# Turning block 1's x on TensorE and turning v by DMA in eight pieces a chunk

## The edit

Block 1's x is turned by TensorE too (`xt` and `xte` take the block as an argument, and `hturn(1, ...)` goes). `vt` turns v with eight DMA transposes of 128x128 a chunk, straight into `vtm`; `vtr` keeps only the three taps of the short convolution, four tiles to a bank in two calls a chunk; `ev` and the unit matrix in `sdiag` go. `mx1` reads two heads a call. The fixed lists of calls of all engines and the choice of PSUM banks are laid out anew around this.

```diff
-            def xt(q4, bank):
+            def xt(b, q4, bank):
+
                 pe.wait_ge(s_consts, 80)
-                pe.wait_ge(s_xn, 2)
-                bk = ps.take(pe, ("xt", q4), bank).bitcast(BF16)
+                pe.wait_ge(s_xn, 2 * b + 2)
+                bk = ps.take(pe, ("xt", b, q4), bank).bitcast(BF16)
                 for g in range(4 * q4, 4 * q4 + 4):
                     for i in range(2):
                         mm = e.transpose(bk[:, 256 * (g % 4) + 128 * i:256 * (g % 4) + 128 * (i + 1)],
...
 
-            def vtr(n, h, bank):
+            def vtr(n, p, bank):
+
                 b, c = divmod(n, 2)
                 fm_done(pe, "v", b)
                 pe.wait_ge(s_vh, b + 1)
                 pe.wait_ge(s_sdiag, 1)
-                bk = ps.take(pe, ("vtr", n, h), bank)
-                for i in range(2):
-                    m = 2 * h + i
-                    lo, hi_ = 256 * i + 128, 256 * (i + 1)
-                    e.matmul(bk[:, 256 * i:hi_].rearrange("p (r t) -> p r t", r=2), vv[b % 2][:, m, 4 + 128 * c:132 + 128 * c],
-                             sdv[:, 0:3 * m + 2:3 * m + 1, :], start=True, stop=False, skip_group_check=True)
-                    e.matmul(bk[:, lo:hi_], vv[b % 2][:, m, 3 + 128 * c:131 + 128 * c],
-                             sdv[:, 3 * m + 2, :], start=False, stop=False, skip_group_check=True)
-                    mm = e.matmul(bk[:, lo:hi_], vv[b % 2][:, m, 2 + 128 * c:130 + 128 * c],
-                                  sdv[:, 3 * m + 3, :], start=False, stop=True, skip_group_check=True)
+                bk = ps.take(pe, ("vtr", n, p), bank)
+                for m in range(4 * p, 4 * p + 4):
+                    for j in range(3):
+                        mm = e.matmul(bk[:, 128 * (m % 4):128 * (m % 4 + 1)], vv[b % 2][:, m, 4 - j + 128 * c:132 - j + 128 * c],
+                                      sdv[:, 3 * m + j, :], start=(j == 0), stop=(j == 2), skip_group_check=True)
                 mm.then_inc(s_vtr, 1)
 
             def spec(n, nm, half, bank):
                 if nm == "c":
                     pe.wait_ge(s_eb, n + 1)
                 else:
-                    pe.wait_ge(s_ev, 4 * n + 4)
+                    pe.wait_ge(s_v[n % 2], 128 * (n // 2 + 1))
                 bk = ps.take(pe, ("spec", n, nm, half), bank)
                 src = eb if nm == "c" else vtm[n % 3]
                 mat = {"a": "fa", "c": "f64"}[nm]
...
             def y(n, p, bank):
-                pe.wait_ge(s_ev, 4 * n + 4)
+                pe.wait_ge(s_v[n % 2], 128 * (n // 2 + 1))
                 pe.wait_ge(*ps.read("fin", n))
                 if n:
...
 
-            def xte(q4):
-
-                q.wait_ge(s_xt, q4 + 1)
-                q.wait_ge(*last_cast(0))
-                q.copy(hb[0][:, 1024 * q4:1024 * (q4 + 1)], ps.view("xt", q4).bitcast(BF16)).then_inc(ps.free("xt", q4), 1)
+            def xte(b, q4):
+
+                q.wait_ge(s_xt, 2 * b + q4 + 1)
+                q.wait_ge(*last_cast(b))
+                q.copy(hb[b][:, 1024 * q4:1024 * (q4 + 1)], ps.view("xt", b, q4).bitcast(BF16)).then_inc(ps.free("xt", b, q4), 1)
...
-            def mx1(n, h):
-                if h == 3:
+            def mx1(n, p):
+                v.wait_ge(s_vtr, 2 * n + p + 1)
+                v.wait_ge(s_m0a, 3 * n + 2 + p)
+                if p:
                     v.wait_ge(s_m0v, n + 1)
-                else:
-                    v.wait_ge(s_m0a, 3 * n + h + 1)
-                m = m01[h][:].rearrange("p (i t) -> p i t", i=2)
-                e.scalar_tensor_tensor(m, ps.view("vtr", n, h).rearrange("p (i r t) -> p i r t", i=2, r=2)[:, :, 1, :],
-                                       mixes(n)[:, h, 1:2], m, ALU.mult, ALU.add).then_inc(ps.free("vtr", n, h), 1)
+                for h in (2 * p, 2 * p + 1):
+                    last = e.scalar_tensor_tensor(m01[h][:], inPs(ps.view("vtr", n, p), h), mixes(n)[:, h, 1:2], m01[h][:],
+                                                  ALU.mult, ALU.add)
+                last.then_inc(ps.free("vtr", n, p), 1)
 
             def ebs(n):
...
+                        a.wait_ge(s_vtr, 4 * (b - 1))
+                        for n in (2 * b - 4, 2 * b - 3):
+                            a.wait_ge(s_v[n % 2], 128 * (n // 2 + 1))
                     out = vv[b % 2][:, tiles, 4:260]
                     src = bk.rearrange("p (m t) -> p m t", m=2)
...
 
-            def ev(n, h):
-                a.wait_ge(s_vtr, 4 * n + h + 1)
-                a.wait_ge(s_vz, 1)
-                if n >= 2:
-                    a.wait_ge(s_eb, n - 1)
-                if n >= 3:
-                    a.wait_ge(s_xf_mm, 4 * (n - 3) + 2)
-                    a.wait_ge(s_y, 2 * (n - 2))
-                    for half in range(2):
-                        a.wait_ge(*ps.read("lg", n - 3, half))
-                src = ps.view("vtr", n, h).rearrange("p (i r t) -> p i r t", i=2, r=2)
-                e.copy(head(vtm[n % 3], h).rearrange("p (i t) -> p i t", i=2), src[:, :, 0, :]).then_inc(s_ev, 1)
-
...
             def hturn(b, i):
                 d.wait_ge(s_xn, 2 * b + i + 1)
-                if b == 1:
-                    d.wait_ge(*last_cast(1))
-                else:
-                    for k in KINDS:
-                        d.wait_ge(s_proj[k], 4 * (b - 1))
-                    d.wait_ge(s_gmm, b - 1)
+                for k in KINDS:
+                    d.wait_ge(s_proj[k], 4 * (b - 1))
+                d.wait_ge(s_gmm, b - 1)
                 e.dma_start(hb[b % 2].rearrange("p (g t) -> p g t", g=8)[:, :, 128 * i:128 * (i + 1)], xn[i],
                             transpose=True).then_inc(s_h[2 * (b % 2) + i], 16)
+
+            def vt(n):
+                b, c = divmod(n, 2)
+                fm_done(d, "v", b)
+                if n < 3:
+                    for k in W1T:
+                        d.wait_ge(*last_cast(k))
+                if n >= 2:
+                    d.wait_ge(s_v[n % 2], 128 * (n // 2))
+                    d.wait_ge(s_eb, n - 1)
+                if n >= 3:
+                    d.wait_ge(s_xf_mm, 4 * (n - 3) + 2)
+                    d.wait_ge(s_y, 2 * (n - 2))
+                    for half in range(2):
+                        d.wait_ge(*ps.read("lg", n - 3, half))
+                for m in range(8):
+                    e.dma_start(vtm[n % 3][:, 128 * m:128 * (m + 1)], vv[b % 2][:, m, 4 + 128 * c:132 + 128 * c],
+                                transpose=True).then_inc(s_v[n % 2], 16)
 
             def kt(n):
                 b, c = divmod(n, 2)
```

In SyncE's list, about the start and one block of the middle:

```diff
...
-            ld(24); ld(25); ld(26); ld(27); ld(28); ld(29); ld(30); ld(31); ld(32); ld(33); ld(34); ld(35); xld(2)
-            xld(3); ld(36); ld(37); ld(38); ld(39); ld(40); ld(41); ld(42); ld(43); ld(44); ld(45); ld(46); ld(47)
-            hturn(1, 0); hturn(1, 1); ld(48); ld(49); ld(50); ld(51); ld(52); ld(53); ld(54); ld(55); xld(4); xld(5)
...
+            ld(24); ld(25); ld(26); ld(27); ld(28); ld(29); ld(30); ld(31); ld(32); ld(33); ld(34); xld(3); xld(2)
+            ld(35); ld(36); ld(37); ld(38); ld(39); ld(40); ld(41); ld(42); ld(43); ld(44); ld(45); ld(46); ld(47)
...
+            kt(4); vt(6); vt(7); bld(0); wost(3); kt(5); hturn(5, 0); hturn(5, 1); xld(12); xld(13); vt(8); kt(6)
```

More of the change, by code:

```diff
@@ L320, in build_nc @@
         s_cast = [sem("stage%d_cast" % i) for i in range(15)]
+        s_v = [sem("v%d_turned" % i) for i in range(2)]
         s_x = [sem("x%d_landed" % i) for i in range(2)]
@@ new lines, in _ @@
+            proj("k", 1, 1, 0, 6); sqmm("k", 0, 0, 7); proj("q", 0, 0, 0, 5); proj("k", 1, 1, 1); proj("q", 0, 0, 1)
+            proj("k", 1, 1, 2); sqmm("k", 0, 1, 0); proj("q", 0, 0, 2); proj("k", 1, 1, 3); proj("q", 0, 0, 3)
+            proj("q", 0, 1, 0, 4); proj("k", 1, 2, 0, 3); conv64("k", 1, 0, 2, 1); proj("q", 0, 1, 1)
+            proj("k", 1, 2, 1); kkt(1, 7); proj("q", 0, 1, 2); proj("k", 1, 2, 2); proj("q", 0, 1, 3)
+            proj("k", 1, 2, 3); proj("q", 0, 2, 0, 0); proj("k", 1, 3, 0, 6); conv64("q", 0, 0, 5, 2)
@@ new lines, in _ @@
+            proj("k", 1, 3, 1); kkt(0, 1); proj("k", 1, 3, 2); proj("q", 0, 2, 1); proj("k", 1, 3, 3)
+            proj("q", 0, 2, 2); lv(1, 0, 7); proj("v", 0, 0, 0, 4); proj("q", 0, 2, 3); proj("v", 0, 0, 1)
+            conv64("k", 1, 1, 3, 2); proj("q", 0, 3, 0, 5); proj("v", 0, 0, 2); proj("q", 0, 3, 1); lv(0, 0, 1)
+            proj("v", 0, 0, 3); proj("q", 0, 3, 2); proj("v", 0, 1, 0, 6); proj("q", 0, 3, 3); proj("v", 0, 1, 1)
+            lv(0, 1, 7); lv(1, 1, 0); proj("v", 0, 1, 2); conv64("q", 0, 1, 2, 3); proj("v", 0, 1, 3); lv(0, 2, 1)
@@ new lines, in _ @@
+            proj("v", 0, 2, 0, 4); proj("q", 1, 0, 0, 5); proj("v", 0, 2, 1); proj("q", 1, 0, 1); attm(0, 7)
+            proj("q", 1, 0, 2); sqmm("q", 0, 0, 0); lv(0, 3, 2); conv64("v", 0, 0, 6, 1); sqmm("q", 0, 1, 3)
+            lv(1, 2, 7); proj("v", 0, 2, 2); proj("q", 1, 0, 3); proj("v", 0, 2, 3); proj("q", 1, 1, 0, 2)
```

(144 more changed lines are left out.)

688 lines of the change are left out of this document (259 added, 429 removed).

## What the kernel has to compute

```python
def delta_rule_chunkwise(q, k, v, beta, chunk=32):   # 4 heads, 256 wide
    q = l2norm(q); k = l2norm(k); v = v * beta[..., None]; k_beta = k * beta[..., None]
    A = jnp.einsum('bhncd,bhned->bhnce', kbc, kc)
    T = jnp.linalg.inv(eye + jnp.tril(A, -1))
    u = T @ vc; w = T @ kbc
    def body(S, inp):
        attn = jnp.where(tri, q_i @ k_i.T, 0.0)
        u_i = u_i - w_i @ S
        o_i = q_i @ S + attn @ u_i
        S = S + k_i.T @ u_i
...
q, k, v = (silu(causal_dwconv(x @ W, conv)) for W, conv in ((Wq, conv_q), (Wk, conv_k), (Wv, conv_v)))
delta_out = delta_rule_chunkwise(q, k, v, sigmoid(x @ Wb))
local_short = causal_dwconv(v, fir_short)            # 3 taps
local_long = causal_dwconv(v, fir_long)              # 31 taps
local_mix = p0 * v + p1 * local_short + p2 * local_long      # p = softmax(x @ Wl + bl)
o = w_global * delta_out + (1.0 - w_global) * local_mix
attn_out = (o * rsqrt(mean(o * o) + 1e-5) * rms_w) @ Wo
...
h = _layernorm(x) * (1 + ca) + sa                    # x: [8, 2048, 1024]
x = x + ga * attn_out(h)
h = _layernorm(x) * (1 + cb) + sb
x = x + gb * tanh(((h @ weight) @ aux_weight1) @ aux_weight2 + bias)
```

## Baseline

| | |
|---|---|
| median of 3 runs | 666.75 us |
| the profiled execution | 670.67 us |
| span of its slowest core | 669.0 us |
| spans of the 8 cores | 654.7 to 669.0 us |
| TensorE busy | 612.3 us (92%), 6762 products |
| VectorE busy | 553.3 us (83%) |
| ScalarE busy | 408.5 us (61%), of it 64 copies of v from PSUM 23.7 us |
| transposes of block 0's x on TensorE | 16, 1.6 us |
| DMA queue q1 (SyncE, ScalarE) | 89990 packets, 81.37 MB, 49.4% of 16 engines' span |
| time of DMA engines taken, 50 to 100 us | share 1.00 |
| time of DMA engines taken, 400 to 500 us | share 0.28 |

### Profiler output for the unedited kernel

How to read it: one execution, slowest core, us unless ns; L and a number is a source line. 1 busy time by engine, 2 the same in 40 slices (tenths; PEclk the granted TensorE clock), 3 DMA queues, 4 the chain that set the end, 5 groups by cost and what they waited for, 6 DMA issues and landing times.

```text
span 669.0 us, 20377 instructions; the slowest of 8 cores (654.7 to 669.0 us)
## 1 busy us (share of the span) xinstructions
PE 612.3 (92%) x6762; PEld 435.5 (65%) x6762; DVE 553.3 (83%) x1549; ACT 408.5 (61%) x901; POOL 100.5 (15%) x89
## 2 busy tenths in 40 slices
...
GB/s 224 318 312 299 289 269 289 267 87 86 122 144 17 97 136 80 111 132 55 80 160 41 105 77 70 50 19 159 13 44 219 156 99 201 174 111 202 185 181 141
DMA packets 113339, 97.38 MB, mean 146 GB/s; under 512 B 68931, under 2 KB 94163, under 8 KB 113110
## 3 DMA queue, kind: packets, MB, share of 16 engines
q1 hardware_dynamic: 89990, 81.37, 49.4%
...
## 4 chain that ended last, share of the span: by engine, by line
PE 68%; DMA 15%; DVE 6%; SPq 4%; issue 4%; ACT 2%; POOL 0%; DVEq 0%; ACTq 0%; POOLq 0%
PE ps L589 19%; PE ps L810 8%; PE ps L800 8%; PE ps L608 6%; PE ps L525 2%; DVE cdiag L1154 2%; SPq L2116 2%; PE ps L731 2%; DMA z_k<-w 2%; DMA h<-w1t 2%; DMA mst<-wmod 2%; PE ps L780 2%; PE ps L772 2%; PE ps L708 2%; PE ps L759 2%
## 5 line engine op out<-in xcount | busy, mean ns | idle before, releaser
L589 PE MATMUL ps<-h,wk_sb 128*128 128x256 bf16 x512 | 76.9, 281 | 4.1 <-DVE h L1275 3.1
L589 PE MATMUL ps<-h,wq_sb 128*128 128x256 bf16 x512 | 76.9, 275 | 1.9 <-DVE wq_sb L1011 1.9
L589 PE MATMUL ps<-h,wv_sb 128*128 128x256 bf16 x512 | 77.2, 276 | 0.0
L800 PE MATMUL ps<-wk_sb,ofm 128*128 128x512 bf16 x256 | 62.0, 386 | 2.2 <-DMA ofm<-o_d 2.2
L810 PE MATMUL ps<-wf_sb,wq_sb 128*128 128x512 bf16 x256 | 60.5, 379 | 0.0
L589 PEld LDWEIGHTS ps<-h,wk_sb 128*128 128x128 bf16 x512 | 48.6, 100 | 14.8 <-issue 6.9
L589 PEld LDWEIGHTS ps<-h,wq_sb 128*128 128x128 bf16 x512 | 48.3, 99 | 11.7 <-issue 3.4
L589 PEld LDWEIGHTS ps<-h,wv_sb 128*128 128x128 bf16 x512 | 47.6, 99 | 7.6 <-issue 1.0
L1386 DVE TENSOR_TENSOR E<-NN,cb_sb 128x512 bf16<-128x512 bf16 x112 | 49.7, 449 | 2.1 <-PE ps L660 1.0
L800 PEld LDWEIGHTS ps<-wk_sb,ofm 128*128 128x128 bf16 x256 | 24.8, 99 | 29.2 <-issue 4.6
L810 PEld LDWEIGHTS ps<-wf_sb,wq_sb 128*128 128x128 bf16 x256 | 24.7, 98 | 27.0 <-issue 0.2
...
## 6 DMA issues: line engine op xcount, KB each, us to landing
...
```

Of the source, the lines that this page charges most:

```text
L589: mm = e.matmul(bk[:, 256 * i:256 * (i + 1)], wsb[k][:, 2048 * p + 256 * g + 128 * i:2048 * p + 256 * g + 128 * (i + 1)], hb[b % 2][:, 256 ...
L800: mm = e.matmul(bk, ofm[n % NOF][:, 128 * g:128 * (g + 1)], wk_sb[:, 1024 * g + 512 * half:1024 * g + 512 * half + 512], start=(g == 0), s ...
```

## Forecast, written ahead of the run

TensorE was taken to set the pace from 200 to 500 us. From 666.75 us, 7.0 us for products and 3 for the start came off, 2 for issues were added: 658.75, say 658.5 us, range 648 to 672 us.

## Timing with the edit

Slower: a run takes 7.6% more time than it did.

The kernel became slower: 717.71 and 719.61 us against 667.54 us (median) before, a ratio of 1.0762, 95% interval 1.0688 to 1.0837.

A forecast was written before the change was run, and what follows sets the result against it.

The forecast's parts named there:

- what eight DMA transposes a chunk cost SyncE's queue: In SyncE's queue: 128 new issues, eight pieces taking from 1.2 to 9.8 us a chunk, charged 2 us in the sum.
- The way to the other side: SyncE's queue: at 1.23 us a piece, issuing delays k's and x's turning; kernel ends at 678 us; slower by over 0.5%: 0.25.
- TensorE's saving in the products: On TensorE: v's first product narrows from 256 to 128 columns, saving 0.05 to 0.06 us a tile, 7.0 us in all.
- ScalarE's 64 copies saved: On ScalarE: 64 copies, 23.7 us, go; they lie beside TensorE's work and were said to give little.
- The start: Around 87 us: without block 1's x turnings in SyncE's queue, q and v loads leave earlier; 4 us less 1 us, 3 us.

## Looking back

### Why the prediction was wrong

The forecast was 658.5 us, faster; the kernel took about 718 us, slower by 7.6%. Point by point:

- **The step that failed: what eight DMA transposes a chunk cost SyncE's queue.** For 128 new issues I charged 2 us in the sum, on the ground that "SyncE has the time on average". The main cause of the outcome is that an issue of a DMA transpose costs about 1.2 us of the issuing queue at every width tried, so that 128 of them take 158 us (1.233 us each, the median; 173.5 us as the durations add up) of a queue that works in order, between 152 and 580 us. With the same bytes, order and products but one issue a chunk, the kernel took 660.75 us (ratio to before 0.9812); with eight, the ratio is 1.0762. That is 9.7%, some 63 us, for the number of issues alone, v's own later arrival included.
- **An average was the wrong measure.** x's loads and turnings, k's turning and wo's pieces go through the same queue, each behind its own wait and due at its own time; some 10 to 13 us of issuing a chunk, and three times 20 to 24 us in one run for two chunks, come ahead of them. With eight issues a chunk of constants, which nobody reads, added to the kernel before, it took 761.03 us (ratio 1.1344), so the delay of what stands behind is enough for such a loss. TensorE also idled 15.9 us directly for v; the share of v's own lateness stays open. The kernel with four issues a chunk took 670.26 us (ratio 0.9972): the cost is small with 64 issues and large with 128. That the queue has room between its waits for the first and not for the second is how I read it.
- **The way to the other side was named and priced too low.** It said that 157 us of issuing delay k's turning and x's by 1 to 2 us in each of 16 chunks, and end at 678 us. The sum of the issuing came out close (158 us by the median, 173.5 us in fact); the delay for each chunk did not: a load of x followed the turning ahead of it by 28.7 us (188.29 to 217.03 us), where the kernel before took 9.8 us, 19 us more in one place. The range, up to 672 us, did not even reach 678 us.
- **What comes on top: TensorE's clock.** TensorE waited more, and the granted clock of the core shown fell to 0.942 on average, with 0.86 from 250 to 300 us; before it was 0.972. With one issue a chunk it is 0.976. The same products kept TensorE busy 618.5 us with eight issues and 605.5 us with four, both over 6778 records; so I estimate that some 13 us of the loss are slower products, and the rest of the 51 us between these two spans (716.2 and 664.9 us) is waiting. The two levels can be seen in the product starts: with eight issues TensorE idled for 4.79 us, and nine narrow products after 267.77 us then took 0.96 us (107 ns each, granted clock 0.50, 1.2 GHz), where twelve took 0.67 us (56 ns each, 2.4 GHz) in the kernel with one issue. The Trainium skill, "TensorE: Matmul & The Clock Gate", Part 1, has the same two levels, and says the clock follows how busy the engine has been; these stretches agree.
- **TensorE's saving in the products was right.** 128 columns off the first product of each tile: 0.168 us a tile in place of 0.22, 128 x 0.052 = 6.7 us against 7.0 counted. With one issue a chunk (v's values shifted) the kernel is 1.9% faster than before (1.3 to 2.4%), 12.6 us; the products account for 6.7 us if their saving came off the end in full, and how the rest is shared among ScalarE's 64 copies saved and the newly laid lists, the start among them, was not taken apart.
- **The start: 3 us were counted for block 1's x on TensorE, and by itself it brought nothing.** With only block 1's x moved to TensorE the kernel took 672.21 us against 671.91. The reason given, q loads that go out up to 9.6 us earlier, held for the first load only (7.3 us). The last of the four went out 0.6 us earlier, because the queue waited for the casts that free these loads' buffers, and two copies of x now stood ahead of the casts on VectorE. The first projection began 2.2 us later behind the transposes and copies. With all lists laid anew it began at 91.07 us in place of 93.10 us, so the start of the kernel as changed may have gained; that was not measured apart.

The Trainium skill, "SBUF — State Buffer", section "The DMA setup-cost knee", states that a DMA pays a fixed part of about 2 us, mostly for its completion, and little for setup. The fastest piece here lands 2.2 us after its issue, which agrees as to the size; what counted here was the time of the issuing queue, 1.2 us a transpose. The Trainium skill, "Advanced Engine Details and Errata", section "X-Bar Transpose (TRN2)", states that transpose DMAs are as fast as regular ones. No run here compares the two for moving bytes; in the queue a regular load of 512 KB takes as little as 0.33 us to issue and a transpose at least 1.07 us.
